# Attention over four batches: the end of a batch laid into the first blocks of the next

**Trace summary.** The page is one execution under the profiler, slowest core; times in us unless marked ns, Lnnn a source line. Parts: engine busy times, 40 slices in busy tenths (PEclk is TensorE's granted clock), DMA queues, the critical chain, the costliest instruction groups (busy, mean ns, idle before and its releaser), DMA issues. The chain is left out here.

```text
span 1902.6 us, 23210 instructions
## 1 busy us (share of the span) xinstructions
PE 1676.1 (88%) x6342; PEld 861.3 (45%) x6342; DVE 1356.6 (71%) x1659; ACT 1097.6 (58%) x1539; POOL 1141.9 (60%) x704
## 2 busy tenths in 40 slices
PE   2999998799989889999889998757999999999995
PEld 2433343333333333334333333325667667666664
DVE  6268876347786436888445767635998998998996
ACT  2247674136675225767324767425777778777774
POOL 0037665207756504767521767624988988988985
PEclk7999999899999899999989999877999999999996
DMA  8200101310010230110140000137101201202101
GB/s 295 93 17 29 34 23 51 101 56 28 23 40 12 76 119 17 34 34 18 50 133 1 6 12 12 50 106 297 45 24 65 88 17 72 88 17 72 44 14 52
DMA packets 80772, 112.52 MB, mean 59 GB/s; under 512 B 10914, under 2 KB 44202, under 8 KB 79786
## 3 DMA queue, kind: packets, MB, share of 16 engines
q1 hardware_dynamic: 80682, 111.44, 17.7%
HBM read 69.01 MB, written 42.30 MB: 59 GB/s over the span
## 5 line engine op out<-in xcount | busy, mean ns | idle before, releaser
L519 POOL TENSOR_TENSOR part_sum<-part_sum,probs 128x1024 f32<-128x1024 f32 x192 | 453.5, 2362 | 157.4 <-ACT probs L623 147.2
L1403 PE MATMUL ffn_psum<-x_parts,w 128*128 (+1 forms) x1408 | 361.6, 402 | 36.9 <-DMA x_parts<-x_parts_scratch 16.5
L619 ACT ACTIVATE probs<-score_psum 128x1024 f32<-128x1024 f32 x256 | 249.7, 1022 | 224.3 <-PE score_psum L942 213.1
L1224 POOL TENSOR_TENSOR gate_up_sum<-part 128x512 f32<-128x512 f32 x176 | 269.3, 1532 | 98.9 <-DVE part L1344 98.1
L942 PE MATMUL score_psum<-qT,kT 64*128 64x512 f32 x1024 | 275.3, 655 | 46.4 <-DVE run_max L722 35.3
L1403 PEld LDWEIGHTS ffn_psum<-x_parts,w 128*128 128x128 f32 x1408 | 258.7, 189 | 126.3 <-DVE part L1344 25.4
L733 DVE TENSOR_TENSOR probs<-probs,max_psum 128x1024 f32<-128x1024 f32 x256 | 298.2, 1205 | 24.2 <-PE max_psum L962 24.2
L623 ACT ACTIVATE probs<-probs 128x1024 f32<-128x1024 f32 x256 | 260.5, 1058 | 82.2 <-DVE probs L733 79.7
L722 DVE TENSOR_TENSOR run_max<-score_psum,run_max 128x1024 f32<-128x1024 f32 x192 | 234.8, 1223 | 96.7 <-ACT probs L619 91.4
L1344 DVE SCALAR_TENSOR_TENSOR part<-ffn_psum,consts,part 128x512 f32<-128x512 f32 x352 | 248.1, 741 | 54.2 <-PE ffn_psum L1403 28.6
L903 PE MATMUL general_psum<-probs,v 128*64 128x512 f32 x1024 | 241.0, 613 | 18.4 <-ACT probs L623 17.5
(11 more groups left out here) (97 smaller groups left out, 1885.0 us busy)
## 6 DMA issues: line engine op xcount, KB each, us to landing
x_parts_scratch<-probs SPq DMA_DIRECT2D x64, 256.0 KB, 2.8
x_parts<-x_parts_scratch SPq DMA_DIRECT2D x7, 2048.0 KB, 7.9
x_in<-in_L_attn_x_dram SPq DMA_DIRECT2D x48, 256.0 KB, 2.7
ffn_values<-stage SPq DMA_DIRECT2D x33, 256.0 KB, 3.5
w<-ffn_values SPq DMA_DIRECT2D x11, 768.0 KB, 14.4
residual<-in_L_attn_x_dram SPq DMA_DIRECT2D x32, 256.0 KB, 2.8
x_scratch<-x_out SPq DMA_DIRECT2D x32, 256.0 KB, 2.1
residual<-x_scratch SPq DMA_DIRECT2D x8, 1024.0 KB, 5.2
```

The costliest lines, as they stand in the source:

```text
L519: nc.gpsimd.tensor_tensor(part_sum[:], part_sum[:], probs[:, c % 2, t], ALU.add).then_inc(part_sum_step, 1)
L619: nc.scalar.activation(probs[:, c % 2, t], score_psum[:, g % 2], ACT.Copy).then_inc(raw_done, 1)
L1224: nc.gpsimd.tensor_tensor(gate_up_sum[:, s, which, :], part[:, s, 2 * which, :], part[:, s, 2 * which + 1, :], ALU.add).then_inc((gate_sum ...
L1403: last = nc.tensor.matmul(psum[:, bank, :], w[:, i, which * KT + k, :], x_part(ph.chunk_of(use), part, k), start=part == 0, stop=part == 1)
```

**Starting point.**

- time, median of 3: 1902.78 us (1902.23 to 1904.62)
- the profiled execution: 1904.44 us, span 1902.6 us
- TensorE (PE) busy: 1676.1 us, 88%
- VectorE (DVE) busy: 1356.6 us, 71%
- ScalarE (ACT) busy: 1097.6 us, 58%
- GpSimd (POOL) busy: 1141.9 us, 60%

**Computes.**

```python
q, k, v = (layernorm(x) @ Wq + bq, ... @ Wk + bk, ... @ Wv + bv)   # 8 heads of 64
scores  = einsum('bdsh,bdth->bdst', q, k) / SCALE
feats   = einsum('bdst,bdth->bdsh', softmax(scores, axis=-1), v)
x  = x + feats @ Wo + bo                                           # x1
gate, up = split(layernorm(x) @ w_gate_up.T)                       # 1408 each, FP4
y  = (silu(gate) * up) @ w_down.T                                  # FP4
x  = x + y / sqrt(mean(y * y) + EPS)
```

**Modification.** The tail of every batch but the last goes into the next batch's blocks 0 to 3: its block 6 and 7 become blocks -2 and -1 of the next batch, its `wo` and `x1t` get groups (two units each) of their own. The program now has three stages: first batch, a loop body for the two in the middle, last batch (with the old tail). `x1t` goes through the general banks instead of `max_psum`, its parts get a buffer of their own instead of a piece of `probs`, the sums of blocks 6 and 7 are inverted in the small shape as those of the others, and v is kept by pairs of heads, with a copy of the last pair. Four v tiles of the next batch are made in block 7.

```diff
-EARLY_V = 2
+EARLY_V = 4
-XT_UNITS = (44, 45, 46, 47, 50, 52, 53, 54)
-QK_UNITS = ((2, 4, 10, 12), (18, 20, 26, 28), (34, 36, 37, 42), (50, 58, 60, 61))
-V_UNITS = (0, 1, 3, 5, 6, 7)
+GROUPS_A = UNITS // 2
+WO_GROUPS = (5, 5, 6, 7, 8, 9, 10, 11)
+SCALE_GROUPS = (6, 6, 7, 8, 9, 10, 11, 12)
+NORM_X1_GROUPS = (7, 7, 8, 9, 10, 11, 12, 13)
+X1T_GROUPS = (8, 9, 9, 10, 11, 12, 13, 14)
+QK_GROUPS = ((1, 2, 4, 6), (9, 13, 14, 15), (17, 18, 19, 21), (25, 27, 28, 29))
+V_GROUPS = (0, 1, 2, 3)
+NEXT_V_GROUPS = (29, 30, 30, 31)
+XT_GROUPS = (22, 22, 23, 23, 25, 25, 26, 26)
...
+def attention_fillers(has_before, has_next):
+    filler = {g: [] for g in range(GROUPS_A)}
+    for c in range(-2 if has_before else 0, BLOCKS - 2):
+        filler[4 * (c + 2)] += [("pv", c, 1), ("sum", c)]
+    for i in range(EARLY_V, ST):
+        filler[V_GROUPS[i - EARLY_V]].append(("v", i))
+    if has_before:
+        for i in range(ST):
+            filler[WO_GROUPS[i]].append(("wo", i - ST))
+        for i in range(ST):
+            filler[X1T_GROUPS[i]].append(("x1t", i - ST))
+    if has_next:
+        for i in range(ST):
+            filler[XT_GROUPS[i]].append(("xt", ST + i))
+    for p in range(PAIRS if has_next else PAIRS - 1):
+        for n, g in enumerate(QK_GROUPS[p]):
+            filler[g].append(("qk", p + 1, n))
+    if has_next:
+        for i, g in enumerate(NEXT_V_GROUPS):
+            filler[g].append(("v", ST + i))
+    for c in range(-1 if has_before else 0, BLOCKS - 1):
+        filler[4 * (c + 1) + 3].append(("pv", c, 0))
+    return filler
...
-    IN_RING = ("xt", "qk", "v", "pv", "sum", "wo")
+    IN_RING = ("xt", "qk", "v", "pv", "sum", "wo", "x1t")
+    first = Stage(None, True, lead, [])
+    body = Stage(first, True, [], [])
+    last = Stage(body, False, [], attention_tail())
...
-        v = sb("v", [P, ST, F])
+        v = sb("v", [P, PAIRS + 1, ST, P])
+        x1_parts = sb("x1_parts", [P, 2, 2, KT, P], f32r)
-        x1_parts = probs[:, 0, ST - 2:].bitcast(f32r).rearrange("p s n (k t) -> p s n k t", k=KT)
...
+        def stages(eng, program):
+            program(Place(first, 0, 0))
+            with eng.Fori(0, BATCH - 2) as loops:
+                program(Place(body, loops + 1, loops))
+            program(Place(last, BATCH - 1, BATCH - 2))
...
+            def move_last_pair(ph):
+                if ph.has_before:
+                    act.wait_ge(values_done, ph.b * (2 * BLOCKS) + VALUES)
+                for n in range(2):
+                    use = ("v", ST - 1 - n)
+                    act.wait_ge(emptied[ph.bank(use)], ph.empty(use))
+                nc.scalar.activation(v[:, PAIRS], v[:, PAIRS - 1], ACT.Copy).then_inc(last_pair_moved, 1)
...
                 if kind == "x1t":
                     i = use[1]
-                    dve.wait_ge(x1_high_ready, b * ST + (i + 1))
-                    nc.vector.tensor_tensor(x1_parts[:, i % 2, 1], max_psum[:, i % 2, :].rearrange(
+                    dve.wait_ge(x1_high_ready, ph.b * ST + (i + 1))
+                    nc.vector.tensor_tensor(x1_parts[:, i % 2, 1], general_psum[:, bank, :].rearrange(
                         "p (k t) -> p k t", k=KT), x1_parts[:, i % 2, 0].bitcast(f32), ALU.subtract
                         ).then_inc(x1_split, 1)
+                    dve.wait_ge(x1_split, ph.b * ST + (SPLIT + i + 1))
+                    dve.sem_inc(emptied[bank], 1)
...
         @block.tensor
+            def program(ph):
+                for G in range(GROUPS_A):
+                    c, j = G // 4, G % 4
+                    scores(ph, 2 * G)
+                    scores(ph, 2 * G + 1)
+                    if j == 0 and (c or ph.has_before):
+                        spread_max(ph, c - 1)
+                    for use in ph.filler[G]:
...
+                        project(ph, use)
+                    if j == 3:
+                        transpose_max(ph, c)
+                for use in ph.tail:
...
-    nc = _bacc.Bacc("TRN2", target_bir_lowering=False, num_devices=1)
+    nc = _bacc.Bacc("TRN2", target_bir_lowering=False, num_devices=1, dynamic_dma_scratch_size=1024)
```

More of the change, by code:

```diff
@@ L285, in build_attention, with __init__ @@
[L285 to L289, removed]
+    IN_RING = ("xt", "qk", "v", "pv", "sum", "wo", "x1t")
+    class Stage:
+        def __init__(self, before, has_next, lead, tail):
+            self.has_before, self.has_next, self.tail = before is not None, has_next, tail
+            self.filler = attention_fillers(self.has_before, has_next)
+            uses = lead + [u for g in range(GROUPS_A) for u in self.filler[g]] + tail
+            self.uses = uses = [u for u in uses if u[0] in IN_RING and u[0::2] != ("pv", 1)]
+            start = before.end if before else 0
+            self.end = (start + len(uses)) % 2
+            self.bank = {u: (start + n) % 2 for n, u in enumerate(uses)}
+            self.turns = [sum(self.bank[u] == k for u in uses) for k in range(2)]
+            self.turn = {u: sum(self.bank[o] == self.bank[u] for o in uses[:n]) for n, u in enumerate(uses)}
+            if before:
+                for u, own in (("pv", BLOCKS - 2, 0), ("pv", -2, 0)), (("qk", PAIRS, 3), ("qk", 0, 3)):
+                    back = len(before.uses) - before.uses.index(u)
+                    self.bank[own], self.turn[own] = (start - back) % 2, -((back + 1) // 2)
+            self.order = {u: n for n, u in enumerate(u for u in uses if u[0] != "pv")}
@@ L292, in build_attention @@
+    lead = [("xt", i) for i in range(ST)] + [("qk", 0, n) for n in range(4)] + [("v", i) for i in range(EARLY_V)]
+    first = Stage(None, True, lead, [])
+    body = Stage(first, True, [], [])
+    last = Stage(body, False, [], attention_tail())
+    assert body.end == first.end
     DIRECT = BLOCKS - HALVES
     FEW = 16
+    XN = 4
     ctx = ExitStack()
@@ L381, in build_attention, with __init__, bank, base @@
         block = ctx.enter_context(nc.Block(name="attention"))
[L383 to L402, removed]
+        RAW, MAXED, SPLIT, VALUES, SUMS, FEATS, NORMED, SHIFTED, STORED = 2, 1, 1, 1, 1, 1, XN, 2, 1
+        class Place:
+            def __init__(self, stage, b, loops):
+                self.stage, self.b, self.loops = stage, b, loops
+                self.filler, self.tail = stage.filler, stage.tail
+                self.has_before, self.has_next = stage.has_before, stage.has_next
+            def bank(self, use):
+                return self.stage.bank[use]
+            def base(self, before, per_loop):
+                if self.stage is first:
+                    return 0
+                return self.loops * per_loop + before
+            def done(self, use):
+                return self.base(len(first.order), len(body.order)) + (self.stage.order[use] + 1)
+            def turn(self, use):
+                bank = self.stage.bank[use]
+                return self.base(first.turns[bank], body.turns[bank]) + self.stage.turn[use]
+            def empty(self, use):
+                return self.turn(use) + 1
+        def stages(eng, program):
[3 more added lines that the diff above has]
+            program(Place(last, BATCH - 1, BATCH - 2))
         WEIGHTS_STORED = 16 * 3 * FI
@@ L469, in _ @@
             sp.dma_start(bo_rows[:], bo.rearrange("(a n) -> a n", a=1).to_broadcast([P, F])).then_inc(wo_loaded, 16)
[L470 to L481, removed]
+            for n in range(XN):
+                sp.sem_inc(stored[n], STORED)
@@ new lines, in _ @@
+            for n in range(2):
+                sp.sem_inc(parts_stored[n], STORED)
+            def program(ph):
[3 more added lines that the diff above has]
+                        for i in range(ST):
+                            if WO_GROUPS[i] + 1 == G:
+                                store_x1(ph, i - ST)
+                                if i + XN < ST:
+                                    load_residual(ph.b, i + XN - ST)
+                            if X1T_GROUPS[i] + 1 == G:
+                                store_parts(ph, i - ST)
+                    if ph.has_next:
+                        for m in range(2 * ST):
+                            if LOAD_UNITS[m] // 2 == G:
+                                load_x(m, ph.b)
+                    if c >= 2 or ph.has_before:
+                        if j == 1:
+                            move_sums(ph, c - 2)
+                        if j == 2:
+                            spread_recip(ph, c - 2)
+                    if G == RESIDUAL_GROUP:
+                        for i in range(XN):
+                            load_residual(ph.b, i)
@@ L482, in program @@
                 parts = 0
[L483 to L486, removed]
+                for i in range(ST if ph.tail else 0):
+                    store_x1(ph, i)
                     if i + XN < ST:
-                        load_residual(b, i + XN)
+                        load_residual(ph.b, i + XN)
@@ L489, in program @@
                     if i >= XN:
-                        store_parts(b, parts)
```

(208 more changed lines are left out.)

368 lines of the change are left out of this document (153 added, 215 removed).

**Effect.** The kernel now needs 3.0% less time.

| | before | after |
|---|---|---|
| time, median | 1902.51 us (1901.96 to 1904.62, 4 runs) | 1845.01 us (1843.07 to 1850.77, 4 runs) |
| the profiled execution | 1904.44 us, span 1902.6 us | 1843.07 us, span 1841.0 us |
| TensorE busy | 1676.1 us | 1651.9 us |
| VectorE busy | 1356.6 us | 1327.5 us |

The ratio is 0.9701, 95% interval 0.9678 to 0.9724: 57.5 us faster, against a forecast of 73.

The account below looks back on a forecast made before the run. TensorE was taken to set the pace around the change. Per border 19.4 idle + 9 clock - 4 new waits = 24.4 us saved, 73 us for three: 1902.8 - 73 = 1830 us, range 1803 to 1858.

Parts of the forecast that it names:

- What bounds the kernel: Around the change TensorE sets the pace: at a border between batches busy 100.64 of 120 us, at clock 0.90.
- The idle time that goes: At each of three borders between batches, TensorE's idle time of 19.4 us is saved.
- The half clock that comes back: At each border, work time lost to half clock returns: at most 12 us, taken as 9 us.
- New waits for the two general banks: At each border, x1 transposes wait for banks that ScalarE and VectorE empty behind softmax work: 4 us lost.
- The last batch's end stays as it is.: The last batch's end, like the feed-forward part, was said to stay as it is.
- The strongest way to slower: Later batches' first twelve groups: bank emptying delays TensorE 3 us a group, clock halved; 1927 us; chance of slower 0.05.

**Why the prediction was right in direction and range, and what it mis-sized.**

The main cause of the 57.5 us is that TensorE, which sets the pace of attention, no longer stands idle and at half clock between two batches. With every batch's tail put back behind it, and the x1 transposes of the tails in the banks of the maximum (`max_psum`) as before, the kernel took 1895.92 us; with the overlap it took 1845.01. So 50.9 us come with the overlap. That holds what the smaller reciprocals of blocks 6 and 7 give, which were not tried apart from it. Step by step:

- **What bounds the kernel.** The forecast said TensorE, since at a border it was busy 100.64 of 120 us at a clock of 0.90. Right: 120 us around a border now hold 112.5 us of work at 0.96 to 0.97, and a middle batch fell from 306.8 to 288.6 us. The Trainium skill, page "Perfetto Trace Analysis", section "Optimization Strategy", says that where the most-contended engine changes over time, performance may be improved by interleaving the regimes. Here that condition is not met, as TensorE is the busiest engine in both stretches (171.45 of 180 us within a batch, 100.64 of 120 at a border); interleaving paid all the same, since it filled TensorE's own waits.
- **The idle time that goes: 19.4 us a border, 58.2 for three.** Nearly right. The idle time at the three borders was 19.5, 19.4 and 17.1 us, 56.0 in all. All of it went but one wait of 3.0 us at the third batch's first scores, so 53.0 us.
- **The half clock that comes back: 9 us a border, 27 for three.** Nearly right: the same 6342 products took 24.2 us less. Of that, 23.8 us lie ahead of the last tail, 7.9 a border; the last tail took 2.3 more and the feed-forward stage 2.8 less. The Trainium skill, page "TensorE: Matmul & The Clock Gate", section "HAM oscillation — how this bites in real kernels", reckons the loss as half of the time spent at the lower clock, which was the forecast's ceiling of 12; the 7.9 us a border measured lie under it.
- **New waits for the two general banks: 4 us a border, 12 for three.** This is the step that failed, by size. They were 7.3, 7.5 and 5.2 us, 20.0 in all. The forecast saw the mechanism (VectorE empties a bank only behind its softmax work) and counted one such wait a border. The order of the fillers made two long ones: two transposes behind one projection in a group, and a product of probabilities and values behind a projection and a transpose in another. With those fillers spread in the later batches the kernel took 1832.94 us, 12 us less and almost the forecast's 1830. Of the 18 us of waits that this took away, 5.8 came back as waits of the scores for VectorE's running maximum.
- **"The last batch's end stays as it is."** Wrong, a small step. Its transposes share the two banks as well. The stretch from the last scores to the first feed-forward product grew from 99.2 to 102.8 us, 2.6 us of it by longer waits of TensorE; with those transposes back in the banks of the maximum it took 98.1. Without overlap, where all four batches have such a tail, the shared banks cost 30.8 us (1926.75 against 1895.92): in the first batch's tail a projection followed the one before it after 6.3 us instead of 3.9.
- **Waits that the forecast did not have.** The scores' waits for the running maximum fell by 7.5 us (35.3 to 27.8), a wait of 1.1 us for `v` went, and waits for `xnT` rose by 2.9: 5.7 us of gain that stood in no step. That these made up for some of the missed 8 us at the banks is luck.
- **The strongest way to slower**, waits of 3 us in each of twelve groups and half clock through all of them, did not come: such waits stood in two groups a border, and eight products behind the first took 6.26 instead of 3.70 us.

The sum, forecast against measured: idle time 58.2 against 53.0, clock 27 against 24.2, new waits 12 against 20.0, the tail's waits 0 against 2.6, other waits 0 against 5.7 of gain; 73 against 60.3 us in the profiled runs, and 57.5 us by the medians. Not settled: which of the other parts makes the kernel without overlap, with the transposes in the banks of the maximum, 0.4% faster than before (1895.92 us, ratio 0.996); what the smaller reciprocals give; and what TensorE waits for at the start of the third batch.

**What to carry to other kernels.**

Where the busiest engine idles between two rounds of a loop, add up its idle time and the time at half clock in that stretch: that sum is what laying one round's end into the next can give. Here it was 85 us by forecast and 77 us measured (53.0 idle, 24.2 clock). What it costs, here 20.0 us of new waits instead of the 12 forecast, is read from the buffers that the moved work must share: write down the order of uses of a two-bank ring in each group, and count every use that needs the bank of the use two places before it, where the engine that empties that bank has other work queued first. Put no two short uses behind a long one. And look at what a move leaves behind: a group of scores left without a filler waited 3.17 us for VectorE's running maximum.

**What the runs showed of the hardware.**

- The lower clock came behind short waits too. In the changed kernel eight products took 6.26 us behind waits of 3.22 and 0.98 us (granted clock 0.57 from 412 to 420 us), and 5.19 us behind waits of 1.91 and 1.38 us (0.77 from 984 to 991.3 us). Before these waits eight took 3.70 us.
- Fewer waits gave back less clock than they had seemed to cost. Spreading the fillers raised the granted clock at the first border from 0.89 to 1.00 and lowered it behind, from 0.99 to 0.97. Over the three later batches it took away 9.2 us of idle time and 3.8 us of TensorE's work time.
- The same instructions of the first batch took 231.8 us in the changed kernel and 234.7 in the one with only the last tail's transposes moved, at a mean granted clock of 0.99 and 0.98. TensorE's waits for the maximum in it were 8.9 us in both. A difference of 3 us between two single profiles by itself says nothing.
